# A graph-attention and GIN kernel: chunk 0's scores by way of DRAM, and another order of work in the opening

**Trace summary.** One profiled execution on the slowest core, in us unless ns is written; L12 is line 12 of the kernel. 1 busy time (PEld: TensorE's weight loads), 2 busy tenths in 40 slices (PEclk: granted clock), 3 DMA queues, 4 the chain that ended last, 5 costly groups with the idle time before them and its releaser, 6 DMA issues.

```text
span 707.3 us, 17257 instructions
## 1 busy us (share of the span) xinstructions
PE 679.9 (96%) x7239; PEld 563.4 (80%) x7239; DVE 531.0 (75%) x898; ACT 520.7 (74%) x737; POOL 209.0 (30%) x237
## 2 busy tenths in 40 slices
PE   7579999999998999999999999999999999999996
PEld 6479999999898899999999999999984444444554
DVE  3899999999999999999899899899777011111013
ACT  3799999996999998899999999999622232322143
POOL 5016605587045445425424044042211000000000
PEclk9879999999999999999999999999999999999998
DMA  9949999929608907904931010001016023443001
GB/s 197 105 104 271 154 106 237 89 18 231 67 2 169 145 2 140 166 12 145 134 39 50 13 17 2 2 10 23 2 44 224 16 58 120 149 149 121 29 15 31
DMA packets 48171, 63.83 MB, mean 90 GB/s; under 512 B 23136, under 2 KB 41184, under 8 KB 45664
## 3 DMA queue, kind: packets, MB, share of 16 engines
q0 software_dynamic: 18432, 16.79, 26.1%
q1 hardware_dynamic: 29184, 45.70, 19.7%
q10 hardware_dynamic: 480, 0.26, 0.2%
HBM read 96.21 MB, written 16.84 MB: 160 GB/s over the span
## 4 chain that ended last, share of the span: by engine, by line
PE 66%; DVE 2%; ACT 0%; issue 0%; ACTq 0%; DVEq 0%
PE ps L618 22%; PE ps L625 20%; PE ps L742 14%; PE ps L724 5%; PE ps L800 2%; PE ps L732 2%; DVE ring L1241 1%; PE ps L784 1%; PE ps L778 0%; PE ps L790 0%; DVE ring L1233 0%; ACT s_all L1049 0%; DVE stats L1224 0%; DVE stats L1443 0%; DVE sums L1439 0%
## 5 line engine op out<-in xcount | busy, mean ns | idle before, releaser
L874 ACT ACTIVATE ring<-s_all,dbig 128x512 fp8e4<-128x512 f32 x576 | 420.1, 858 | 15.7 <-PE ps L618 15.7
L618 PE MATMUL ps<-parts,ring 128*128 128x132 f16 x4096 | 260.7, 221 | 0.8 <-DVE ring L1233 0.8
L618 PEld LDWEIGHTS ps<-parts,ring 128*128 128x128 fp8e4 x4096 | 253.4, 97 | 3.1 <-issue 1.0
L625 PE MATMUL ps<-parts,maskT 128*128 128x260 f16 (+1 forms) x2048 | 236.8, 273 | 4.2 <-issue 2.2
L1241 DVE TENSOR_SCALAR ring<-s_all,dneg 128x512 uint8<-128x512 f32 x448 | 227.8, 605 | 10.1 <-PE ps L618 9.9
L625 PEld LDWEIGHTS ps<-parts,maskT 128*128 128x128 fp8e4 x2048 | 194.3, 99 | 28.5 <-issue 4.7
L1233 DVE TENSOR_TENSOR ring<-ring,maskT 128x2048 int32<-128x2048 int32 x64 | 151.8, 2372 | 5.5 <-ACT ring L874 4.5
L502 POOL DMA_DIRECT2D mask<-in_adj_dram x128 | 82.3, 653 | 64.1 <-ACT uw L927 26.8
L1439 DVE TENSOR_TENSOR sums<-ps,xs 128x512 f32<-128x512 f32 x7 | 4.8, 692 | 117.7 <-PE ps L732 117.7
L742 PE MATMUL ps<-maskT,mask 128*128 128x512 fp8e4 x320 | 74.4, 387 | 0.0
L742 PEld LDWEIGHTS ps<-maskT,mask 128*128 128x128 f16 x320 | 30.6, 96 | 43.5 <-issue 5.1
(11 more groups left out here) (137 smaller groups left out, 418.7 us busy)
## 6 DMA issues: line engine op xcount, KB each, us to landing
mask<-in_adj_dram POOLq DMA_DIRECT2D x128, 128.0 KB, 17.6
mask_words<-maskT SPq DMA_DIRECT2D x6, 2048.0 KB, 12.0
maskT<-mask_words SPq DMA_DIRECT2D x4, 2048.0 KB, 8.4
s_all<-s_rows SPq DMA_DIRECT2D x7, 1024.0 KB, 12.2
xs<-in_x_dram SPq DMA_DIRECT2D x8, 512.0 KB, 13.7
ring<-mask_words SPq DMA_DIRECT2D x2, 2048.0 KB, 11.8
mask<-in_L_gnn_x_dram SPq DMA_DIRECT2D x16, 128.0 KB, 2.5
x_sums<-x_turned_sums SPq DMA_DIRECT2D x128, 16.0 KB, 5.9
```

Source lines behind the costliest of these rows:

```text
L618: mm = pe.matmul(ps[:, bank, at:at + HB], ringf8[:, c % RING, h, t * P:(t + 1) * P, k], head_parts[:, c * K + k, h], start=h in first, sto ...
L625: return pe.matmul(ps[:, 2 * t + 1, HB:HB + width], maskTf8[:, par, c, t * P:(t + 1) * P, k], z_x2_part[:, c * K + k, r, 0:width], start=s ...
L874: return act.activation(ringf8[:, c % RING, h, :, k], s_all[:, par, h, :], ACT.Relu, bias=dbig[:, c * K + k, h:h + 1], scale=STEP_GAIN, sa ...
```

**Timings so far.**

- Time, median of 3: 708.81 us
- Profiled execution, its own time: 709.15 us
- Its span: 707.3 us
- TensorE matmuls busy: 679.9 us (96%)
- VectorE busy: 531.0 us (75%)
- ScalarE busy: 520.7 us (74%)
- VectorE busy, 20 to 50 us: 8.90, 10.00, 9.97 of each 10 us
- TensorE busy, 30 to 60 us: 1.69, 7.80, 10.00 of each 10 us
- Granted TensorE clock, 10 to 20, 30 to 40, 40 to 50, 50 to 60 us: 0.83, 0.59, 0.73, 1.00
- DMA engines' mean busy share, 10 to 30 us: full (1.1)

**Task.**

```python
def _L0_gnn_ref(h, adj, W, a):                     # attention
    hp = (h @ W).reshape(n, H, FH)
    a_src, a_dst = (a[:, :FH], a[:, FH:])
    s = jnp.einsum('nhf,hf->hn', hp, a_src)
    d = jnp.einsum('nhf,hf->hn', hp, a_dst)
    e = jax.nn.leaky_relu(s[:, :, None] + d[:, None, :], 0.2)
    e = jnp.where(adj[None, :, :] > 0, e, -jnp.inf)
    attn = jax.nn.softmax(e, axis=2)
    out = jnp.einsum('hij,jhf->ihf', attn, hp).reshape(n, H * FH)
    return jax.nn.elu(out)

def _cxin_conv(x, a, eps, W, b):                   # GIN
    ax = a @ x
    h = ax + (1.0 + eps[0]) * ax
    for i in range(3):
        h = jax.nn.relu(h @ W[i].T + b[i])
    return h

x = _layernorm(x + _L0_gnn_ref(x, adj, L0_W, L0_a))
merged = concatenate((_cxin_conv(x, adj, eps1, W1, b1), _cxin_conv(x2, adj, eps2, W2, b2)), axis=1)
x = _layernorm(x + merged @ Wm.T + bm)
```

**Modification.** Chunk 0's scores are turned by one TensorE transpose of `s_cols` after the third projection group, copied out by ScalarE, stored to DRAM and loaded into all partitions. `w_src_all`, its four copies and the four matmuls go. One turned-x copy on VectorE goes ahead of the attention columns; the last projection group's maximum is read from PSUM and its copy to SBUF comes behind the scores; 6 warming matmuls open the kernel instead of 10. In chunk 0, ScalarE does some comparisons earlier, VectorE splits two comparison blocks around the preparation of x2, and `second_parts(2)` stands behind the last mask tile. In chunk 3, the evacuation of chunk 2 stands behind the second comparison block, ahead of the masking of the first. The diff, without the declarations:

```diff
@@ -46,7 +47,7 @@
 ACT_FIRST = (11, 9, 7, 10, 9, 7, 12, 10)
 ACT_SECOND = (9, 8, 8, 8, 9, 9, 9, 9)
 X2_FROM = 4
-WARM_OPENING = 10
+WARM_OPENING = 6
 WARM_OPERANDS = 14
 SLOPE = 0.2
 LN_EPS = 1e-5
@@ -287,7 +291,7 @@
         def s_there(n, par):
 
             if isinstance(n, int) and n == 0:
-                return s_first, 2
+                return s_first, 16
             return s_landed[par], (n + par) * 8
 
         def gin_chunks(eng, step):
@@ -401,6 +405,12 @@
                     sp.wait_ge(dve_steps, (n - 1) * NC)
                     load_s(n, par)
                     store_x2_sums(n - 2)
+
+            sp.wait_ge(s_first_row_ready, 1)
+            sp.dma_start(s_first_dram, s_first_rows[:]).then_inc(s_first_stored, 16)
+            sp.wait_ge(s_first_stored, 16)
+            sp.dma_start(s_all[:, 0, :, :].rearrange("p h n -> p (h n)"),
+                         s_first_dram.rearrange("r i -> (r i)").partition_broadcast(P)).then_inc(s_first, 16)
 
             sp.wait_ge(adj_landed[K - 1], 16 * NB)
             for t in range(K):
@@ -506,12 +516,12 @@
             load_chunk(0)
             pool.wait_ge(top_ready, 1)
             pool.partition_all_reduce(topall[:], top[:], P, RMAX).then_inc(topall_ready, 1)
-            pool.wait_ge(s_first_sums, 2)
+            pool.wait_ge(xw_sums, NC)
             pool.wait_ge(x2_landed, 16 * NB * K)
-            load_chunk(1, range(K // 2))
+            load_chunk(1, range(1))
             pool.wait_ge(x2_top, 1)
             pool.partition_all_reduce(x2top[:, 1:2], x2top[:, 0:1], P, RMAX).then_inc(x2_topall, 1)
-            load_chunk(1, range(K // 2, K))
+            load_chunk(1, range(1, K))
 
             def combine(n, tiles=tuple(range(K))):
 
@@ -568,6 +578,8 @@
                         pe.wait_ge(xw_ready, g - 3)
                         pe.wait_ge(ds_ready, g - 3)
                     for half in range(2):
+                        if g == 3 and half == 1:
+                            pe.wait_ge(s_first_row_ready, 1)
                         for k in range(2):
                             t = g * K + 2 * half + k
                             last = pe.matmul(ps[:, hp_bank(g) + half, k * 256:k * 256 + F + 2 * H],
@@ -585,17 +597,14 @@
             for q in range(K):
                 pe.wait_ge(x_landed[q], 16)
                 turn_x(range(q * NC // K, (q + 1) * NC // K))
-            pe.wait_ge(w_src_ready, 1)
+            pe.wait_ge(wext_ready, 1)
             pe.wait_ge(xt_even, NC // 2)
             pe.wait_ge(xt_odd, NC // 2)
-            project(range(NC))
-
-            pe.wait_ge(xw_ready, 6)
-            pe.wait_ge(ds_ready, 6)
-            for h in range(H):
-                last = pe.matmul(ps[:, h, :], w_src_all[:, h, :], xT[:, 0:CH], start=True, stop=True)
-                if h % 2 == 1:
-                    last.then_inc(s_first_sums, 1)
+            project(range(3))
+            pe.wait_ge(ds_ready, 1)
+            pe.transpose(ps[0:H * K, 7, 0:P], s_cols[:, 0:H * K], ident[:]).then_inc(s_first_turned, 1)
+            project(range(3, NC))
+
             pe.wait_ge(wt_landed, 16 * (2 * L + 1))
             pe.wait_ge(xw_ready, 7)
             pe.wait_ge(ds_ready, 7)
@@ -605,7 +614,6 @@
             pe.wait_ge(xw_ready, NC)
             pe.wait_ge(ds_ready, NC)
             pe.transpose(ps[:, 6, 0:P], s_cols[:], ident[:]).then_inc(s_turned, 1)
-            pe.wait_ge(s_first, 2)
             pe.wait_ge(wt_ready, 1)
             pe.wait_ge(part_ready, K)
             keep_warm(WARM_OPERANDS, 7)
@@ -852,6 +860,8 @@
             def projected(g):
 
                 act.wait_ge(xw_sums, g + 1)
+                if g == NC - 1:
+                    act.wait_ge(ds_ready, NC)
                 bank = hp_bank(g)
                 act.activation(
                     xw[:, g * K:(g + 1) * K, :],
@@ -862,12 +872,12 @@
             act.dma_start(a_all, a.partition_broadcast(P)).then_inc(w_landed, 16)
             for g in range(0, NC, 2):
                 turned_x(g)
-            for g in range(NC):
+            for g in range(3):
                 projected(g)
-            for half in range(2):
-                act.wait_ge(s_first_sums, half + 1)
-                act.activation(s_all[:, 0, half * H // 2:(half + 1) * H // 2, :],
-                               ps[:, half * H // 2:(half + 1) * H // 2, :], ACT.Copy).then_inc(s_first, 1)
+            act.wait_ge(s_first_turned, 1)
+            act.activation(s_first_rows[:], ps[0:H * K, 7, 0:P], ACT.Copy).then_inc(s_first_row_ready, 1)
+            for g in range(3, NC):
+                projected(g)
 
             def greater(n, par, c, k, h):
 
@@ -891,18 +901,21 @@
                 act.activation(vz[:, 0], d_cols[:], ACT.Exp).then_inc(vz_ready, 1)
                 act.activation(vz[:, 1], d_cols[:], ACT.Exp, scale=SLOPE).then_inc(vz_ready, 1)
                 act.wait_ge(dbig_ready, 1)
-                act.wait_ge(s_first, 2)
-                for k, h in steps[0:2]:
+                act.wait_ge(s_first, 16)
+                for k, h in steps[0:3]:
                     greater(0, 0, 0, k, h)
                 first_parts(0)
-                for k, h in steps[2:act_count(0, 0)]:
+                for k, h in steps[3:act_count(0, 0)]:
                     last = greater(0, 0, 0, k, h)
                 last.then_inc(act_steps, 1)
                 first_parts(1)
                 first_parts(2)
                 for c in range(1, NC):
+                    ahead = 2 if c == 2 else 0
                     if c == 2:
                         first_parts(3)
+                        for k, h in steps[:ahead]:
+                            greater(0, 0, c, k, h)
                         act.wait_ge(x2_landed, 16 * NB * K)
                         act.activation(x2part[:, 1], x2raw, ACT.Abs,
                                        accum_out=x2top[:, 0:1]).then_inc(x2_top, 1)
@@ -916,7 +929,7 @@
                         first_parts(6)
                         first_parts(7)
                     wait(act, b_used, c + (1 - RING))
-                    for k, h in steps[:act_count(0, c)]:
+                    for k, h in steps[ahead:act_count(0, c)]:
                         last = greater(0, 0, c, k, h)
                     last.then_inc(act_steps, 1)
 
@@ -1085,6 +1098,12 @@
                 dve.wait_ge(chain, links[0])
 
 
+            def turned_x(g):
+
+                dve.wait_ge(xt_turned, g + 1)
+                dve.tensor_copy(xT_of[:, g], turned_group(g)).then_inc(xt_odd, 1)
+
+            turned_x(1)
             dve.wait_ge(w_landed, 32)
             wv = wext[:, 0:F].rearrange("p (h f) -> p h f", h=H)
             for q, at in ((1, F), (0, F + H)):
@@ -1093,29 +1112,27 @@
                 if q == 1:
                     link(last)
             link(last)
-            for h in range(H):
-                last = dve.tensor_copy(w_src_all[:, h, :], wext[:, F + H + h:F + H + h + 1].to_broadcast([P, P]))
-            last.then_inc(w_src_ready, 1)
-            dve.memset(ln_eps[:], LN_EPS)
-
-            def turned_x(g):
-
-                dve.wait_ge(xt_turned, g + 1)
-                dve.tensor_copy(xT_of[:, g], turned_group(g)).then_inc(xt_odd, 1)
+            dve.memset(ln_eps[:], LN_EPS).then_inc(wext_ready, 1)
 
             def projected(g):
 
                 dve.wait_ge(xw_sums, g + 1)
-                dve.wait_ge(xw_ready, g + 1)
+                if g < NC - 1:
+                    dve.wait_ge(xw_ready, g + 1)
                 bank = hp_bank(g)
                 hp = ps[:, bank:bank + 2, :].rearrange("p b (k n) -> p (b k) n", k=2)
                 dve.tensor_copy(d_cols[:, g * K:(g + 1) * K, :], hp[:, :, F:F + H])
+                if g == NC - 1:
+                    dve.tensor_reduce(top_xw[:, g:g + 1], hp[:, :, 0:F], XY, ALU.max,
+                                      apply_absolute_value=True).then_inc(xw_top, 1)
                 dve.tensor_copy(s_cols[:, g * K * H:(g + 1) * K * H].rearrange("p (h k) -> p k h", h=H),
                                 hp[:, :, F + H:F + 2 * H]).then_inc(ds_ready, 1)
-                dve.tensor_reduce(top_xw[:, g:g + 1], xw[:, g * K:(g + 1) * K, :].rearrange("p t f -> p (t f)"),
-                                  X, ALU.max, apply_absolute_value=True).then_inc(xw_top, 1)
-
-            for g in range(1, NC, 2):
+                if g < NC - 1:
+                    dve.tensor_reduce(top_xw[:, g:g + 1],
+                                      xw[:, g * K:(g + 1) * K, :].rearrange("p t f -> p (t f)"),
+                                      X, ALU.max, apply_absolute_value=True).then_inc(xw_top, 1)
+
+            for g in range(3, NC, 2):
                 turned_x(g)
             for g in range(NC):
                 projected(g)
@@ -1234,14 +1251,15 @@
                                   maskT[:, par, c:c + 1, :].to_broadcast([P, H, CH]),
                                   ALU.bitwise_and).then_inc(b_ready, 1)
 
-            def compare_block(n, par, c):
```

(28 more changed lines are left out.)

**Effect.** New time over old: 1.0029, so close to no change.

The change made the kernel slower: 710.02 us median of 20 runs (708.51 to 712.45) against 708.35 us for 20 runs of the kernel before, a ratio of 1.0029 with a 95% interval of 1.0019 to 1.0038, or 2.05 us. The ratios of this document are estimates of their own and not quotients of the medians; the two medians lie 1.67 us apart. The pair shows where things moved, not how much the median moved.

A forecast was written before the change was run, and what follows sets the result against it. The prediction took VectorE to gate the start of TensorE's rows, with TensorE nearly always busy from about 45.7 us. Sum: 708.8 - 2.3 (opening) - 2.0 (evacuation wait) = 704.5 us, 8 times in 10 between 701.8 and 708.2.

The forecast's parts named there:

- an earlier start of TensorE's rows: Opening: work taken off VectorE's path lets TensorE's operand rows begin sooner, together 2.3 us.
- evacuating chunk 2 ahead of the first masking: Chunk 3: the moved evacuation should remove the 2.0 us that TensorE waits for it.
- The projection's start: Opening: one turned-x copy ahead of the attention columns and four small copies dropped, about 1.0 us.
- The turning of the scores and bank 7's wait: Middle of the projection: the turning of the scores and bank 7's wait for it give back about 0.6 us.
- The last group's scores without the wait for ScalarE's copy: End of the projection: the last group's scores no longer wait for ScalarE's copy, about 0.7 us.
- The third residual part behind the last mask tile: Opening: this 1.2 us part moves behind the last mask tile, so TensorE's rows can begin that much earlier.
- The scores by way of DRAM: Chunk 0: stored and loaded scores land near 30 us, just before VectorE needs them near 30.2 us, with no wait.
- The rival named as strongest: Opening: adjacency loads delay the broadcast to 37 us, VectorE waits 7 us, about 711.5 us; slower by over 0.2%: 0.12.

**Why the prediction was wrong.**

The forecast was 704.5 us, a gain of 4.3 us: 2.3 us from an earlier start of TensorE's rows and 2.0 us from evacuating chunk 2 ahead of the first masking of chunk 3. Measured was a loss of 2.05 us (ratio 1.0029, interval 1.0019 to 1.0038).

**The main cause: the moved evacuation makes VectorE idle where TensorE later waits for VectorE.** Evacuating is copying a finished chunk's sums out of PSUM; masking is what makes a block of comparisons ready for TensorE. With the evacuation alone put back in its place the kernel took 706.93 us, 0.9992 of the kernel before; with the evacuation kept ahead of the masking but split, so that VectorE masks between tiles 1 and 2, it took 708.08 us on another chip, 0.9986 of the kernel before there. In the whole change VectorE, which works in order, reaches the evacuation at 223.6 us with two of chunk 2's four tiles not finished, idles 1.02 and 1.28 us for them, and everything behind is later by that: TensorE, which had waited once for the evacuation, waits 0.19 us for the first masking and 2.49 us for the second. That pair, 0.2 and 2.5 us, stands in all four kernels with the unsplit move. Their ratios (1.0029, 1.0016, 1.0010, 1.0012) average 1.0017; those of the three without it or with it split (0.9992, 0.9993, 0.9986) average 0.9990. The difference, 0.0026 of 708.4 us, is 1.9 us. VectorE's own time says the same: from the end of the 14 comparisons ahead of this place to the end of the second block's masking it needed 17.3 to 17.5 us in the four kernels with the unsplit move, and 15.1 to 15.7 us in the kernel before and the three others.

**The step that failed first: "evacuating chunk 2 ahead of the first masking should remove the 2.0 us".** It removed that wait, and I did not ask whether the sums would be there when VectorE came. The profile of before had the answer: TensorE began its wait at 226.7 us, when chunk 2 was finished, and VectorE's comparisons ahead of the new place ended at 224.9 us, 1.8 us sooner. The size was wrong too. The 2.0 us were one execution's: in the two kernels with the new opening and the evacuation in its old place, TensorE waited 0.77 us for it (14 comparisons before the masking in 5.70 us) and 1.15 us (in 6.95 us; before, 6.92 us).

**The step that failed second: the 2.3 us of an earlier start of TensorE's rows.** With the new opening alone the kernel took 707.31 us, 0.9993 (0.998 to 1.0007): most likely a gain of 0.5 us, with zero inside the interval. Term by term:

- The projection's start, put at 1.0 us earlier: 13.59 us instead of 13.96 us, 0.4 us. VectorE's copies then waited for TensorE's turned x (0.56 us).
- The turning of the scores and bank 7's wait, put at 0.6 us: right. The projection took 8.29 us with them (13.59 to 21.88 us) and 7.65 us in the kernel whose scores came by four matmuls.
- The last group's scores without the wait for ScalarE's copy, put at 0.7 us sooner: from the end of the projection to VectorE's largest values it took 1.91 us instead of 2.14 us, 0.2 us. These values were ready 1.6 us sooner in all, but 1.67 us is clock: the projection of before took 9.32 us with a granted clock of 0.83 between 10 and 20 us, and the same instructions took 7.65 us at 1.00 in the run with the old opening and the rest of the change. There the values were ready at 23.76 us, against 23.79 us in the whole change and 23.52 and 23.59 us in the two kernels with the new opening and the old evacuation: at the same clock the opening gained 0.2 us at most up to this point.
- The sooner values did not arrive further on in the profiled execution: GpSimd's maximum began 3.3 us after they were ready instead of 0.9 us, and VectorE idled 2.17 us. It does not take the broadcast: the same stretch was 2.2 us with the four matmuls and 2.9 us in the old opening with only the evacuation moved, and 2.1 to 2.5 us in the other kernels with store and load. That the broadcast adds nothing to the 3.3 us is not shown.
- The third residual part behind the last mask tile did bring TensorE's rows 1.1 us forward, but not the work behind them: VectorE had the same work to do, so TensorE waited for it at 60.6 and 66.2 us, 0.80 and 1.48 us, where it had not waited before. Where VectorE is busy nearly all the time (9.86 and 10.00 of each 10 us from 50 to 70 us after the change), an earlier start of TensorE alone only moves the wait. TensorE was 2.6 us ahead of before at 48.3 us (1.5 us of that was clock), 0.1 us at 73.3 us, and finished chunk 2 0.7 us later than before (227.4 against 226.7 us).

**What was right.** The scores by way of DRAM were there at 30.1 us, as forecast (near 30 us), by a store of 4.2 us (I had put 3 us) and a load of 8.4 us; VectorE did not wait for them. The close landing was partly luck: the turned row was ready at 17.4 us, 1.1 us sooner than I had put it, and the store took 1.2 us longer. VectorE also came at 31.4 us and not at 30.2 us. ScalarE did wait, 1.79 us, and this was not in the sum. The rival named as strongest, a broadcast at 37 us, did not come; the loss came from the term that looked safest.

**What stays open.** The moved evacuation alone on the kernel before cost 1.0012 (0.9997 to 1.0027), 0.85 us with zero inside the interval, and 2.6 us (1.5 to 3.8 us) as part of the whole change; whether the new opening adds to its cost or both are about 1.7 us is not settled. With the moved evacuation kept, the kernel with four matmuls was 1.3 us faster (0.3 to 2.4 us) than the whole change with its store and load; without the move, store and load cost nothing that the runs can tell (0.9992 and 0.9993). Nor was it found what holds GpSimd's maximum back. In all eight raw traces GpSimd changes its configuration (`MODIFY_POOL_CONFIG`) right behind its first 16 DMA issues, at about 17 us, and its first maximum begins 8.0 to 11.2 us later, though the values were ready 0.9 to 3.3 us before it began; that the one causes the other was not tested.

**What to carry to other kernels.**

Before moving a wait ahead on an engine that works in order, look up when what it waits for is done, and when the engine will come there: the idle time that the move bought here was paid by everything behind it in that queue. If only a part is ready, move only that part, and put other work of the same engine between the parts. A wait read from one profile is one execution's; take its size from several before it goes into a sum.

**What the hardware showed that was not expected.**

A wait of TensorE in the middle of the kernel can cost more than its length. The granted clock by stretches (busy us and instructions of TensorE, weight loads, VectorE, ScalarE and GpSimd, then the clock, the DMA share and GB/s), first of the kernel before, around its 2.0 us wait that ends at 228.7 us, then of the old opening with the rest of the change, around the 2.48 us wait that ends at 241.5 us:

```profile
224.00:228.00 4.00, 2.72 (x39) 2.40 (x36) 4.00 (x9) 4.00 (x9) 0.00 (x0) 1.00 1.03 363
228.00:232.00 4.00, 3.28 (x20) 2.50 (x21) 3.90 (x7) 4.00 (x7) 1.97 (x3) 0.72 1.00 312
```

```profile
236.00:240.00 4.00, 3.01 (x28) 2.41 (x25) 4.00 (x5) 4.00 (x7) 2.27 (x2) 1.00 1.23 113
240.00:244.00 4.00, 2.52 (x24) 2.55 (x25) 4.00 (x8) 4.00 (x7) 0.00 (x0) 0.68 1.22 113
```

The clock was 1.00 (2.4 GHz) up to the wait and partly at the lower level (1.2 GHz) behind it: 32 row matmuls took 5.37 us instead of 3.71 us in the first, 64 head matmuls 5.54 us instead of 4.02 us in the second, so 1.7 and 1.5 us on top of the waits. Of the five profiles with a wait of 2.0 to 2.5 us there, three lost the clock (with the evacuation alone moved, 5.45 us) and two kept it (the whole change, and the four matmuls). Behind the waits of 0.77 to 1.64 us at this place in the three other profiles, no such group ran slow. The whole change's profile kept the clock and before's lost it, which fits the two standing close together while the medians do not; that the lost clock makes up the rest of the medians' difference was not measured.

The Trainium skill's page "TensorE: Matmul & The Clock Gate", section "Part 1: The HAM clock gate", says that the array falls back to half its clock after TensorE has been idle and has to be kept busy to regain it. The traces agree with the fall (0.72 and 0.68 behind the waits above), and add that a wait of 2.5 us was followed by it in two executions and not in two others.

VectorE and GpSimd slow each other in this stage, in all eight profiles. Behind the evacuation GpSimd adds up the sums of chunk 2 (228.2 to 238.2 us in the whole change). The seven comparisons that VectorE makes beside it, ahead of the second block's masking, took 6.8 to 7.8 us; the next seven, with GpSimd idle, took 2.9 us. These 4 to 5 us are a larger part of why the second masking is late than the idle time, and neither order of the evacuation removes them. Earlier, the 14 comparisons run beside GpSimd's 16 DMA issues for the adjacency. Where the issues took 8.7 us (before, the new opening alone, the split evacuation), the comparisons took 6.8 to 6.95 us; where the issues took 10.5 us (the five others), the comparisons took 5.7 us. One of the two gives way, and which one differed between executions. What they share was not tested.
